# Second feed-forward product of a pair of token tiles in seven block products for eight

**Profile.** How to read it: one execution, slowest core, us unless ns; L and a number is a source line. 1 busy time by engine, 2 the same in 40 slices (tenths; PEclk the granted TensorE clock), 3 DMA queues, 4 the chain that set the end, 5 groups by cost and what they waited for, 6 DMA issues and landing times.

```text
span 1314.8 us, 19862 instructions; the slowest of 8 cores (1309.4 to 1314.8 us)
## 1 busy us (share of the span) xinstructions
PE 1270.4 (97%) x6148; PEld 569.4 (43%) x6148; DVE 998.9 (76%) x1380; ACT 767.6 (58%) x1204; POOL 202.4 (15%) x262
## 2 busy tenths in 40 slices
PE   3999999998999999999999999999999999999998
PEld 2444444444434344444444444444444444444443
DVE  6876787778685777877779988788777888777664
ACT  3678677774767656545556556445556545555541
POOL 3030122101212123222222111001001001000000
PEclk9999999999999999999999999999999999999999
DMA  9999499935787445565547755555544456533335
GB/s 277 332 313 296 119 285 326 295 113 161 207 231 207 96 109 119 122 119 117 97 97 131 141 118 114 112 123 111 125 98 99 113 122 114 88 66 66 66 70 106
DMA packets 253400, 197.96 MB, mean 151 GB/s; under 512 B 211824, under 2 KB 220016, under 8 KB 253040
## 3 DMA queue, kind: packets, MB, share of 16 engines
q0 software_dynamic: 32096, 117.46, 31.6%
q1 hardware_dynamic: 221056, 78.97, 30.3%
q10 hardware_dynamic: 144, 0.26, 0.1%
HBM read 105.96 MB, written 41.42 MB: 112 GB/s over the span
## 4 chain that ended last, share of the span: by engine, by line
PE 82%; DVE 7%; DVEq 3%; issue 2%; ACT 2%; DMA 2%; POOL 1%; SPq 0%; ACTq 0%; POOLq 0%
PE pp L942 32%; PE p L972 30%; PE pa L650 16%; PE pp L938 2%; DVEq L474 1%; PE pt L612 1%; DVE ks L472 1%; PE pp L963 1%; DMA wst<-w 1%; DVE bns L375 1%; DVE u L787 1%; DVEq L377 1%; DMA xb<-x 1%; ACT qx2o L889 0%; DVE wst L436 0%
## 5 line engine op out<-in xcount | busy, mean ns | idle before, releaser
L942 PE MATMUL pp<-w1t,xf 128*128 128x512 fp8e4 x2048 | 454.8, 380 | 0.0
L972 PE MATMUL p<-w2f,qx2f 128*128 128x512 fp8e4 x1920 | 419.3, 379 | 0.0
L650 PE MATMUL pa<-xrf,wqt 128*128 128x512 bf16 x1536 | 342.1, 383 | 5.8 <-DVE ks L472 3.2
L867 ACT ACTIVATE h<-pp,st_d 128x1024 bf16<-128x1024 f32 x128 | 142.4, 1113 | 291.0 <-PE pp L942 290.1
L942 PEld LDWEIGHTS pp<-w1t,xf 128*128 128x128 f16 x2048 | 195.6, 98 | 242.4 <-issue 16.7
L972 PEld LDWEIGHTS p<-w2f,qx2f 128*128 128x128 bf16 x1920 | 187.9, 98 | 226.5
L650 PEld LDWEIGHTS pa<-xrf,wqt 128*128 128x128 bf16 x1536 | 150.3, 99 | 185.3 <-issue 14.8
L889 ACT ACTIVATE qx2o<-u,cst,st_s 128x1024 f16<-128x1024 f32 x128 | 151.2, 1228 | 86.7 <-DVEq L798 86.7
L769 DVE SCALAR_TENSOR_TENSOR u<-h,ta,g 128x1024 f32<-128x1024 bf16 (+1 forms) x95 | 153.2, 1652 | 4.2 <-ACT qx2o L889 3.6
L876 ACT ACTIVATE sqj<-h 128x1024 bf16<-128x1024 bf16 x128 | 135.3, 1057 | 18.9 <-ACT h L867 0.4
L787 DVE SCALAR_TENSOR_TENSOR u<-u,ta,bl 128x4096 f32<-128x4096 f32 x32 | 143.5, 4484 | 2.5
(11 more groups left out here) (121 smaller groups left out, 897.4 us busy)
## 6 DMA issues: line engine op xcount, KB each, us to landing
wst<-w POOLq DMA_DIRECT2D x44, 512.0 KB, 7.1
xb<-x SPq DMA_DIRECT2D x36, 512.0 KB, 8.9
w2f<-w POOLq DMA_DIRECT2D x32, 512.0 KB, 12.2
out<-xb POOLq DMA_DIRECT2D x31, 512.0 KB, 6.6
out<-outf POOLq DMA_DIRECT2D x31, 512.0 KB, 6.5
xb<-x POOLq DMA_DIRECT2D x28, 512.0 KB, 4.0
at_scr<-atb SPq DMA_DIRECT2D x16, 512.0 KB, 8.5
u<-w POOLq DMA_DIRECT2D x14, 512.0 KB, 8.0
```

Source lines behind the costliest of these rows:

```text
L650: mm = t.matmul(PS[3 * (s % 2) + q][:, :], WQT[:, 3 * j + q, c, :], XRF[:, i % 2, c, :], start=(c == 0), stop=(c == 7))
L867: sc.activation(H1[:, r, 1024 * c:1024 * (c + 1)], PP[g % 3][:, :], ACT.Gelu, scale=ST_D1[:, n:n + 1], accum_out=GT[:, r, 0, c:c + 1]).the ...
L942: mm = t.matmul(o[h], XF1H[:, r, k, :], W1T[:, k, 1024 * c + 512 * h:1024 * c + 512 * (h + 1)], start=False, stop=(k == 7))
L972: mm = t.matmul(P[:, 512 * h:512 * (h + 1)], QX2F[:, r, k, :], W2T[:, k, 512 * h:512 * (h + 1)], start=(k == 0), stop=(k == 31))
```

**Timings so far.**

| | before |
|---|---|
| median time of three runs | 1317.41 us (1316.33 to 1467.31) |
| span of the profiled execution, slowest core | 1314.8 us |
| spans of the 8 cores | 1309.4 to 1314.8 us |
| TensorE busy | 1270.4 us, 97% |
| VectorE busy | 998.9 us, 76% |
| ScalarE busy | 767.6 us, 58% |
| GpSimd busy | 202.4 us, 15% |
| DMA, mean rate | 151 GB/s |

**Task.**

```python
x = L0_attn_x                                   # [8, 4096, 1024]
xn = _layernorm(x, axis=-1)
x = x + _L0_attn_ref(xn, ...) + _L0_ffn_ref(xn, ...)

def _L0_attn_ref(x, gamma, w_qkva):             # rmsnorm, q/kv/a products, sigmoid(a), a scan over tokens
    return q * kv_scan

def _L0_ffn_ref(x, ln1_g, ln1_b, w1, b1, ln2_g, ln2_b, w2, b2):
    h = layernorm(x, ln1_g, ln1_b)
    h = bitlinear(h, w1, b1)                    # 1024 -> 4096
    h = jax.nn.gelu(h, approximate=False)
    h = layernorm(h, ln2_g, ln2_b)
    h = bitlinear(h, w2, b2)                    # 4096 -> 1024
    return h

def bitlinear(x, w, b):
    dqx = act_quant_fake(x)                     # per token, integers -128..127 times a scale
    dqw = weight_quant_fake(w)                  # -1, 0, 1 times one scale
    return jnp.einsum('btd,hd->bth', dqx, dqw) + b
```

**Modification.** Tiles 2p and 2p+1 form a pair. The left side of their second product is cut into blocks A11, A12 (tile 2p, input chunks 0-15 and 16-31) and A21, A22 (tile 2p+1), w2 into B11, B12, B21, B22 (input chunks by output halves), and the four output blocks are made from seven products of 16 chunks by Winograd's form of Strassen's scheme, with the operands S1 to S4 and the weights TW1 to TW4. They accumulate in two PSUM banks of 512 columns; ScalarE copies what is needed again out of them, or from bank 0 to bank 1 (`seed`), and VectorE finishes two of the four outputs. VectorE forms S1 to S4 in fp16 behind the transposes, and takes the offset off there. GpSimd forms the weight sums once in stage A. The last pair (tiles 30 and 31) is multiplied directly. Further: w2 is summed and rounded ahead of w1; the first layer norm works in place and x has two buffers in stage B; x goes to the output by a DMA from memory to memory, and the attention part is accumulated there by a DMA of its own; the statistics of x in stage A are spread over more slots; the order of the work on all engines is written out for each pair.

The core of the diff:

```diff
+        OC = [XB[:, 2, 0:512], XB[:, 2, 512:1024], XB[:, 3, 0:512], XB[:, 3, 512:1024]]
...
+        B11, B12, B21, B22, TW2, TW3, TW4 = range(7)
+        TW1 = B12
...
+                def weight_sums(k):
+                    g.wait_ge(s_wsgn, max(6, 2 * k + 2))
+                    g.tensor_tensor(w7(TW3, k), w7(B22, k), w7(B12, k), A.subtract, saturate=False).then_inc(s_tw, 1)
+                    g.wait_ge(s_tw, 4 * k + 1)
+                    g.tensor_tensor(w7(TW1, k), w7(B12, k), w7(B11, k), A.subtract, saturate=False).then_inc(s_tw, 1)
+                    g.wait_ge(s_tw, 4 * k + 2)
+                    g.tensor_tensor(w7(TW2, k), w7(B22, k), w7(TW1, k), A.subtract, saturate=False).then_inc(s_tw, 1)
+                    g.wait_ge(s_tw, 4 * k + 3)
+                    g.tensor_tensor(w7(TW4, k), w7(B21, k), w7(TW2, k), A.subtract, saturate=False).then_inc(s_tw, 1)
...
+                    if j >= 6 and i + 2 < NG:
+                        stats_tile(m0 + 4 + j - 6)
...
+            A11, A12, A21, A22, S1, S2 = range(6)
+            S3, S4 = A21, A12
...
+                def copy_x(n):
+                    g.dma_start(rows(out_h, n), rows(x_h, n)).then_inc(s_xo[n % 2], 16)
...
+                def add_attention(n):
+                    g.wait_ge(s_xo[n % 2], 16 * (n // 2 + 1))
+                    g.wait_ge(s_atl[n % 2], 16 * (n // 2 + 1))
+                    g.dma_start(rows(out_h, n), ATL[:, n % 2, :], accum_op=A.add).then_inc(s_ata[n % 2], 16)
+                def accumulate(p, b):
+                    g.wait_ge((s_c11, s_c12, s_c21, s_c22)[b], p + 1)
+                    n = 2 * p + b // 2
+                    h = b % 2
+                    g.wait_ge(s_ata[n % 2], 16 * (n // 2 + 1))
+                    g.dma_start(rows(out_h, n)[:, 512 * h:512 * (h + 1)], OC[b],
+                                accum_op=A.add).then_inc(s_acc[b], 16)
...
+                    sync.wait_ge(s_r2, 4 * n + c + 1)
+                    sync.dma_start_transpose(
+                        OPB[:, o, 8 * (c % 2):8 * (c % 2 + 1), :],
+                        QX2[:, 1024 * c:1024 * (c + 1)]).then_inc(s_qt[c], 16)
...
+                def operand_a(p, h):
+                    v.wait_ge(s_qt[2 * h], 16 * (2 * p + 1))
+                    v.wait_ge(s_qt[2 * h + 1], 16 * (2 * p + 1))
+                    v.tensor_scalar(whole(h), whole(h), -HALF, None, A.add)
+                    v.drain().then_inc(s_opa[h], 1)
+                def operand_s3(p):
+                    v.wait_ge(s_qt[0], 16 * (2 * p + 2))
+                    v.wait_ge(s_qt[1], 16 * (2 * p + 2))
+                    v.tensor_scalar(whole(A21), whole(A21), -HALF, None, A.add)
+                    v.drain()
+                    v.tensor_tensor(whole(S3), whole(A11), whole(A21), A.subtract)
+                    v.drain().then_inc(s_s3, 1)
...
+                def operand_s2(p):
+                    product_done(v, p - 1, 6)
+                    v.tensor_tensor(whole(S2), whole(A22), whole(S3), A.subtract)
+                    v.drain().then_inc(s_s2, 1)
+                def operand_s1(p):
+                    product_done(v, p - 1, 5)
+                    v.tensor_tensor(whole(S1), whole(S2), whole(A11), A.add)
+                    v.drain().then_inc(s_s1, 1)
+                def operand_s4(p):
+                    product_done(v, p, 2)
+                    v.tensor_tensor(whole(S4), whole(A12), whole(S2), A.subtract)
+                    v.drain().then_inc(s_s4, 1)
+                def finish_21(p):
+                    product_done(v, p, 4)
+                    v.wait_ge(s_w2, p + 1)
+                    d = (2 * p + 1) % 4
+                    v.scalar_tensor_tensor(OC[2], PB[0][:, :], ST_D2[:, d:d + 1], OC[2],
+                                           A.mult, A.add).then_inc(s_c21, 1)
...
+                def seed(p):
+                    product_done(sc, p, 1)
+                    if p >= 1:
+                        sc.wait_ge(s_c12, p)
+                    sc.activation(PB[1][:, :], PB[0][:, :], ACT.Copy).then_inc(s_seed, 1)
...
+                    sc.activation(OC[b], PB[bank][:, :], ACT.Copy, scale=ST_D2[:, n % 4:n % 4 + 1]).then_inc(done, 1)
...
+                def product(p, i, bank, op, wm, fresh):
+                    for k in range(16):
+                        mm = t.matmul(PB[bank][:, :], OPH[:, op, k, :], w7(wm, k),
+                                      start=(fresh and k == 0), stop=(k == 15), skip_group_check=True)
+                    mm.then_inc(s_p[i], 1)
+                def p1(p):
+                    t.wait_ge(s_opa[0], p + 1)
+                    if p == 0:
+                        t.wait_ge(s_tw, 64)
+                    else:
+                        t.wait_ge(s_c21, p)
+                    product(p, 1, 0, A11, B11, True)
+                def p2(p):
+                    t.wait_ge(s_opa[1], p + 1)
+                    t.wait_ge(s_seed, p + 1)
+                    product(p, 2, 0, A12, B21, False)
+                def p7(p):
+                    t.wait_ge(s_s3, p + 1)
+                    t.wait_ge(s_c11, p + 1)
+                    product(p, 7, 0, S3, TW3, True)
+                def p6(p):
+                    t.wait_ge(s_s2, p + 1)
+                    t.wait_ge(s_seed, p + 1)
+                    product(p, 6, 1, S2, TW2, False)
+                def p4(p):
+                    t.wait_ge(s_a22, p + 1)
+                    t.wait_ge(s_v7, p + 1)
+                    product(p, 4, 0, A22, TW4, False)
+                def p5(p):
+                    t.wait_ge(s_s1, p + 1)
+                    t.wait_ge(s_w2, p + 1)
+                    product(p, 5, 1, S1, TW1, False)
+                def p3(p):
+                    t.wait_ge(s_s4, p + 1)
+                    t.wait_ge(s_c22, p + 1)
+                    product(p, 3, 1, S4, B22, False)
...
-                first(0)
-                first(1)
-                for n in range(NTL):
-                    if n + 2 < NTL:
-                        first(n + 2)
-                    second(n)
...
+                for p in range(LO, HI):
+                    quarter(2 * p + 3, 2)
+                    p1(p)
+                    quarter(2 * p + 3, 3)
+                    p2(p)
+                    quarter(2 * p + 4, 0)
+                    p7(p)
+                    p6(p)
+                    p4(p)
+                    p5(p)
+                    quarter(2 * p + 4, 1)
+                    p3(p)
+                    quarter(2 * p + 4, 2)
+                    quarter(2 * p + 4, 3)
+                    quarter(2 * p + 5, 0)
+                    quarter(2 * p + 5, 1)
```

More of the change, by code:

```diff
@@ L63, in job_slot, with sum2, round2w @@
[L63 to L69, removed]
+NBUF = 32
+NP = 16
+LO, HI = 1, 13
+def sum2(s):
+    if s < 8:
+        return 16 + s, 2, 16 + s
+    if s < 18:
+        return s - 8, 2, s - 2
+    if s < 24:
+        return s - 8, 2, s - 18
+    return s - 8, 3, s
+def round2w(r):
+    if r < 6:
+        return 10 + r, 2
+    if r < 16:
+        return r - 6, 2
+    return (r - 16) % 4, 3 + (r - 16) // 4
@@ new lines, in w2_chunk, with mid_job, early_slot, mid_slot @@
+def w2_chunk(r):
+    return r // 2 + 16 * (r % 2)
+def mid_job(t):
+    if t < 8:
+        return "round", t
+    if t < 56:
+        return ("round", 8 + (t - 9) // 2) if t % 2 else ("sum", (t - 8) // 2)
+    return "sum", 24 + t - 56
+def early_slot(s):
+    return 7 + s * 13 // 32
+def mid_slot(t):
+    return 22 + t * 24 // 64
+LATE = (2, 2, 1, 1, 1, 1, 2, 2, 2, 2, 2, 2, 2, 2, 2, 2)
+NL = sum(LATE)
+def late_slot(m):
+    return 48 + next(i for i in range(len(LATE) + 1) if sum(LATE[:i + 1]) > m or i == len(LATE))
@@ L308, in a_gpsimd @@
                 for i in range(16):
[L309 to L311 removed]
+                    load_round2(16 + i)
+                    load_sum1(8 + i)
+                    if i % 2 == 0:
+                        weight_sums(i // 2)
                 for a in range(24, 32):
[L313 to L323, removed]
+                    load_sum1(a)
@@ L713, in b_gpsimd @@
-                for r in range(2):
-                    g.wait_ge(s_acc[r], 16 * (16 - r))
+                copy_x(0)
+                next_x(4)
+                next_x(5)
+                add_attention(0)
+                add_attention(1)
+                next_x(6)
+                rsd(1)
+                copy_x(3)
+                rsd(2)
+                copy_x(2)
+                accumulate(0, 0)
+                for p in range(LO, HI):
+                    next_x(2 * p + 5)
+                    add_attention(2 * p + 1)
+                    accumulate(p - 1, 2)
+                    copy_x(2 * p + 3)
+                    accumulate(p - 1, 3)
+                    add_attention(2 * p)
+                    copy_x(2 * p + 2)
+                    rsd(2 * p + 1)
+                    next_x(2 * p + 6)
+                    accumulate(p - 1, 1)
+                    accumulate(p, 0)
+                    rsd(2 * p + 2)
@@ new lines, in b_gpsimd @@
+                next_x(31)
```

(255 more changed lines are left out.)

804 lines of the change are left out of this document (459 added, 345 removed).

**Estimate beforehand.** The prediction took TensorE to bound stage B: 1317.4 us before, less 52.4 for the matmuls left out, plus 12 for waits, gave 1277 us, between 1263 and 1300.

**Outcome.** The edit cost 2.2% of the run time.

The change makes the kernel slower: 1348.12 us, the median of four runs (1345.23 to 1461.82), against 1318.38 us before; the ratio is 1.0223, 95% interval 1.0199 to 1.0248. The profiled execution spans 1349.4 us, where that of before spans 1314.8. The runs of either kernel at 1460 us and more are executions disturbed on one die; the ratio leaves them out, and without them the medians are 1345.29 and 1317.41 us.

A forecast was written before the change was run, and what follows sets the result against it.

The forecast's parts named there:

- The saving itself: Stage B, TensorE: 240 matmuls of 512 columns left out take 52.4 us off the path, 3.5 us a pair.
- VectorE's new operand sums: Stage B, VectorE: four 16-bit sums of 2048 elements a pair, at most 2.4 us each, half if 16-bit runs twice as fast.
- The rival forecast: Stage B: sums at the fp32 rate make VectorE the bound, 58 us a pair, about 1345 us; chance of slower 0.04.
- I add 12 us for waits: Stage B: 7 us within the pairs and 5 us at its entry and end, added to the time.
- the waits within the pairs: Stage B's pairs: 7 us in all, some 0.5 us a pair.
- the chain through two banks: Stage B's pairs: two banks chain the products through ScalarE and VectorE, costing some 0.5 us a pair.
- the 5 us of the prediction: Stage B's entry, where w1 comes last, and its end, where a result leaves by accumulating DMAs: 5 us together.

**Why the prediction was wrong.**

- **The saving itself was right.** 240 matmuls of 512 columns were to save 52.4 us, 3.5 us a pair. The shortest pair took 53.53 us for 56.98, 3.45 less, times 15 pairs 51.8 us.
- **VectorE's new operand sums were right.** They were to take 1.2 us each if 16-bit data run twice as fast; they take 1.23 us. VectorE's work was forecast at 48.5 us a pair with this rate, and it took 48.3 (259 of 300 us busy, at 55.95 us a pair). The rival forecast, that the sums run at the fp32 rate and make VectorE the bound, did not come about; that its 1345 us lie near the measured 1348 is luck. The Trainium skill, "VectorE: DVE Perf Modes", has 1224 ns for them, and the trace agrees.
- **The step that failed: "I add 12 us for waits", 5 of them for the entry of stage B and the end and 7 within the pairs.** The losses over the kernel before were 86 us on the slowest core: 40 before stage B began, 30 in it (27 of them in 12 steady pairs) and 15 at its end.
- **The main cause is the 64 weight sums on GpSimd in stage A, which the prediction left out.** They were new work on an engine that was 15% busy, and it looked free. With them alone left out the kernel took 1313.2 us for 1348.1, 35 us less, and stage B began 33.6 us earlier on the median core. They hold VectorE up (one group of small operations took 0.33 us mean for 0.17, single ones 0.8 to 1.6), VectorE's tiles reach TensorE late, and TensorE's waits for them rise from 28 to 44 us. Beside that they stand among w1's last loads in GpSimd's order. The first DMA transpose of stage B took 35 us on the slowest core, for 4 to 5 before, and TensorE waited 16 to 28 us for it on the eight cores; without the sums the longest took 12 to 26 us, and five cores did not wait for it. With the last 24 sums moved behind w1's loads that wait was gone on six cores, but the load of a later tile's x then stood behind the sums: stage B's first tiles ran 13.3 us longer and the kernel took 1346.5 us.
- **The second cause is the output's traffic.** x now goes from memory to memory and the attention part is accumulated in a pass of its own; the DMA engines' share in stage B went from 0.55 to 0.91. With that traffic mostly left out the kernel took 1332.4 us, 16 less. The prediction did not price it, and it had put the waits within the pairs, 0.5 us a pair, down to the chain through two banks. That size was about right for the chain: with little traffic all waits within a pair come to 0.6 us (54.17 us against 53.53). With the traffic, DMA transposes land late (4.7 us for 3.5), ScalarE and TensorE wait behind them, and a pair took 55.95 us on the slowest core.
- **The end** was in the 5 us of the prediction and took 15 us more than before. About 8 of these are the last accumulating DMAs behind the last matmul (11 us for 3.3), seen in the trace alone.
- Not all was found: with no weight sums, two large loads held back and little output traffic the kernel took 1302.8 us, still 26 more than the forecast 1277. Stage B's first tiles and its end ran 16 and 17 us above TensorE's full rate there.
- Left open: what in the gain at the entry is VectorE held up and what is loads behind the sums. Without the sums TensorE waited 16 us less for VectorE's tiles and some 19 us less for the first transpose (medians of the cores), and some 6 us more for the scan. But the two feed one another, as a late stage A also delays w1's rounding and its loads. Nor was it tried what the sums would cost on VectorE, or what the new order, with w1 last, costs by itself.

**What to carry to other kernels.**

Work moved to an idle GpSimd is not free: look at what VectorE does in that stretch, and whether loads stand behind it in GpSimd's order. When a wait is named after a compute engine, follow that engine back one wait further; here it ended at a DMA transpose, slowed by transfers on no chain themselves. Price a saved product against the places where it can be given back, the entry, each pair and the end, part by part, and not as one sum for waits.

**What the runs showed of the hardware.**

- Beside a GpSimd tensor_tensor of 512 fp8 elements (1.1 us) some VectorE operations last until it is over and others don't notice it. Held were tensor_scalar and two-input operations on 4 to 12 elements in SBUF (0.83 to 1.6 us for 0.17), and tensor_scalar on 1024 elements (0.43 to 1.31 us in fp16, 0.81 to 1.38 and more from fp32 to bf16). Not held were batch-norm statistics (0.68 us, 11 times), the scan (1.27 us, 9 times) and a product (0.69 us, 9 times) with one input in PSUM, copies, reciprocals and operations on one element with one input.
- GpSimd is held too: a sum of 1.09 us took 5.09 us beside a VectorE operation with two inputs of 4096 elements in SBUF.
- A DMA transpose beside a filled queue of GpSimd's took 29 to 40 us to land, for 4 to 7 without one, though it is small. With the two 1 MB loads held back it took 17 to 24 us. The Trainium skill, "DMA: Bandwidth & Descriptors", section "Queues, rings and completion order", has the engines take turns between queues packet by packet. The runs fit that, but none shows the turns.
- TensorE idled 7.3 us up to 251.3 us, and its granted clock in the stretch of 250 to 260 us was 0.77, a mean over its two levels.
